# Pair-product scoring: one VectorE instruction instead of two for the rows of a quad, with TensorE's transposes moved ahead of its scores

**Profiler page.** The page is one execution under the profiler, slowest core; times in us unless marked ns, Lnnn a source line. Parts: engine busy times, 40 slices in busy tenths (PEclk is TensorE's granted clock), DMA queues, the critical chain, the costliest instruction groups (busy, mean ns, idle before and its releaser), DMA issues.

```text
span 908.8 us, 19677 instructions
## 1 busy us (share of the span) xinstructions
PE 734.3 (81%) x7433; PEld 289.2 (32%) x7433; DVE 881.1 (97%) x292; ACT 646.5 (71%) x1713; POOL 817.6 (90%) x350
## 2 busy tenths in 40 slices
PE   3777888888788897888889888789887877988983
PEld 1222333333333333333333333333333333333331
DVE  5879899999999999999999999999999999999997
ACT  2448577687776778777767777777777767778676
POOL 5878899999999999999999999999999999999981
PEclk9969899999999999999999999999999999999997
DMA  7999632122112212212211221221221121122530
GB/s 47 103 221 194 142 51 39 22 41 40 30 34 40 34 27 40 41 26 38 41 27 34 40 38 27 40 40 21 40 41 30 34 40 30 31 40 41 170 74 15
DMA packets 40396, 47.92 MB, mean 53 GB/s; under 512 B 19305, under 2 KB 32194, under 8 KB 40386
## 3 DMA queue, kind: packets, MB, share of 16 engines
q0 software_dynamic: 9984, 25.36, 18.3%
q1 hardware_dynamic: 30402, 22.43, 11.8%
HBM read 42.96 MB, written 17.48 MB: 67 GB/s over the span
## 4 chain that ended last, share of the span: by engine, by line
DVE 58%; issue 29%; DMA 5%; POOL 3%; PE 2%; SPq 1%; DVEq 1%; ACT 1%
DVE pairs L378 58%; DMA gathered<-_L_rec_person_embed_dram,near_persons 3%; DMA sum_rows<-sums 2%; PE score L473 1%; POOL pairs L314 1%; SPq L220 1%; POOL gathered L293 1%; DVEq L383 0%; DVEq L373 0%; POOL firsts L299 0%; DVE all_sums L401 0%; SPq L232 0%; PE members L454 0%; DMA raw_rows<-in_r_group_dram 0%; PE score L466 0%
## 5 line engine op out<-in xcount | busy, mean ns | idle before, releaser
L378 DVE TENSOR_TENSOR pairs<-members,ringed 128x3008 f32<-128x3008 f32 (+3 forms) x256 | 862.7, 3445 | 16.6 <-ACT ringed L537 9.8
L314 POOL TENSOR_TENSOR pairs<-ringed 128x2256 f32<-128x2256 f32 (+3 forms) x128 | 609.9, 4784 | 10.9 <-ACT ringed L537 6.3
L473 PE MATMUL score<-pairs,weights 128*32 128x376 f32 x6144 | 553.4, 507 | 55.0 <-ACT gates L562 43.6
L473 PEld LDWEIGHTS score<-pairs,weights 128*32 128x32 f32 x6144 | 191.7, 114 | 337.4 <-issue 313.2
L578 ACT ACTIVATE hidden<-score,bias 128x1128 f32<-128x1128 f32 x127 | 152.6, 1202 | 132.5 <-PE score L473 112.9
L544 ACT ACTIVATE pairs<-ringed 128x47 f32<-128x47 f32 x1024 | 244.6, 330 | 0.0
L454 PE MATMUL members<-ident,gathered 128*128 128x128 f32 (+1 forms) x512 | 130.1, 306 | 101.0 <-DVE pairs L378 85.3
L293 POOL DMA_INDIRECT gathered<-table,near_persons x168 | 161.0, 958 | 42.6 <-issue 39.9
L454 PEld LDWEIGHTS members<-ident,gathered 128*128 128x128 f32 (+1 forms) x512 | 71.4, 139 | 225.9 <-issue 99.6
L580 ACT COPY sums<-score 128x1128 f32<-128x1128 f32 x127 | 138.9, 1093 | 0.0
L562 ACT ACTIVATE gates<-score,bias 128x1128 f32<-128x1128 f32 x31 | 37.2, 1201 | 94.2 <-PE score L466 94.2
(11 more groups left out here) (50 smaller groups left out, 28.0 us busy)
## 6 DMA issues: line engine op xcount, KB each, us to landing
table<-_L_rec_person_embed_dram SPq DMA_DIRECT2D x12, 1040.0 KB
gathered<-table,near_persons POOLq DMA_INDIRECT x168, 3.7
sum_rows<-sums SPq DMA_DIRECT2D x124, 17.6 KB
gate_rows<-gates SPq DMA_DIRECT2D x31, 70.5 KB
all_gates<-gate_rows SPq DMA_DIRECT2D x1, 1692.0 KB, 8.4
all_sums<-sum_rows SPq DMA_DIRECT2D x1, 1692.0 KB, 12.1
all_gates<-gate_rows SPq DMA_DIRECT2D x1, 493.5 KB, 4.5
all_sums<-sum_rows SPq DMA_DIRECT2D x1, 493.5 KB, 6.0
```

The costliest lines, as they stand in the source:

```text
L314: nc.gpsimd.tensor_tensor(rows_of(q % 2, k0, ROWS + 1 - k0), repeated(ringed[:, q, :, 1:G], ROWS + 1 - k0), ring_from(q, k0, ROWS + 1 - k0 ...
L378: nc.vector.tensor_tensor(rows_of(q % 2, k0, nk), repeated(here[:, :, 1:G], nk), ring_from(q, k0, nk), ALU.mult).then_inc(done, 1)
L473: last = nc.tensor.matmul(score[CT * t:CT * (t + 1), q % 2, s, 0:SEG], weights[:, c, :], pairs[:, q % 2, c, t, s * SEG:(s + 1) * SEG], sta ...
```

**Starting point.**

| | before |
|---|---|
| median of 3 runs | 916.76 us (916.06 to 925.92) |
| the profiled execution's own time | 910.58 us |
| span of its profile | 908.8 us |
| VectorE busy | 881.1 us (97%) |
| GpSimd busy | 817.6 us (90%) |
| TensorE matmul busy | 734.3 us (81%) |
| ScalarE busy | 646.5 us (71%) |
| mean granted TensorE clock | 0.955 of full speed |

**Task.**

```python
first = jnp.sum(first_embed[group][..., 0], axis=1)      # group: (512, 48)
v = person_embed[group]                                  # (512, 48, 256)
iu, ju = np.triu_indices(48, k=1)                        # 1128 pairs
e = v[:, iu, :] * v[:, ju, :]
h = sigmoid(einsum('bpd,dh->bph', e, W1) + b1)           # HID = 30
a = sigmoid(einsum('bph,ho->bpo', h, W2) + b2)[..., 0]
second = einsum('bpd,bp,d->b', e, softmax(a, axis=1), p)
return sigmoid(first + second) * 2.0 - 1.0
```

**Patch.** In every quad but the very last one of the kernel, VectorE's two multiplications (8 rows, then the other 8 or 9) become one over all its rows, and the semaphore between them is raised no more. TensorE, which scored the first segment while the second multiplication ran, now waits for the one multiplication, transposes the quad after next, and then scores the three segments one behind the other.

```diff
+                        parts = ((1, rows_dve(n, q), s_edve),)
+                        if is_last_quad(n, q):
+                            parts = ((1, SEG_ROWS, s_first_seg), (1 + SEG_ROWS, rows_dve(n, q) - SEG_ROWS, s_edve))
-                        for k0, nk, done in ((1, SEG_ROWS, s_first_seg), (1 + SEG_ROWS, rows_dve(n, q) - SEG_ROWS, s_edve)):
+                        for k0, nk, done in parts:
                             nc.vector.tensor_tensor(rows_of(q % 2, k0, nk), repeated(here[:, :, 1:G], nk),
                                                     ring_from(q, k0, nk), ALU.mult).then_inc(done, 1)
...
-                        pe.wait_ge(s_first_seg, STEP_QUADS * n + q + 1)
-                        scored = [make_scores(q, 0)]
-                        pe.wait_ge(s_edve, STEP_QUADS * n + q + 1)
-                        if not beyond(n, q + 2):
-                            transpose_quad((q + 2) % STEP_QUADS, n + 1 if q < 2 else n + 2)
+                        if is_last_quad(n, q):
+                            pe.wait_ge(s_first_seg, 1)
+                            scored = [make_scores(q, 0)]
+                            pe.wait_ge(s_edve, STEP_QUADS * n + q + 1)
+                        else:
+                            pe.wait_ge(s_edve, STEP_QUADS * n + q + 1)
+                            if not beyond(n, q + 2):
+                                transpose_quad((q + 2) % STEP_QUADS, n + 1 if q < 2 else n + 2)
+                            scored = [make_scores(q, 0)]
                         scored.append(make_scores(q, 1))
```

**Estimate beforehand.** VectorE looked like the limit, but GpSimd, at the same period, was taken to hold it. An early gain of perhaps 1 us, against a small loss of 0.1 us a step or so, gave 919 us, range 907 to 942.

**Outcome.** The kernel now needs 1.8% more time.

The changed kernel takes 930.08 us (median of 4 runs, 927.41 to 935.55) against 916.5 us (median of 4 runs) for the kernel before. The ratio is 1.018, with a 95% interval of 1.014 to 1.022: slower, by 13.6 us. (A ratio is estimated from the single runs, so its third figure can differ from the quotient of the medians.) Its profiled execution took 928.76 us, its span is 927.0 us. The profiled execution of the kernel before was quicker than those four (910.58 us), so the two spans lie 18.2 us apart, more than the medians; what follows accounts for the 18.2.

The account below looks back on a forecast made before the run.

Parts of the forecast that it names:

- A fixed part of each instruction is saved: VectorE's multiplications: one instruction fewer gains 0.05 to 0.08 us per quad, 6 to 10 us if VectorE alone set the pace.
- GpSimd has the same period: GpSimd steps in 26.83 us without visible wait, so a faster VectorE is held by scores needing GpSimd's rows.
- Behind quad 0 the way through the gates to quad 1's scores: From VectorE's end of q = 0 to quad 1 scored: 12.1 us becomes 13.5, against 13.4 until VectorE wants the buffer.
- In most quads there is room.: TensorE's first segment, about 1.4 us, now comes behind VectorE; in most quads there is room, through q = 0 little.
- The strongest way to the slower side: Half clock falls into q = 0, delays the gates by 1.5 us more, VectorE waits in most steps: about 955 us.

**Why the change made the kernel slower, and the prediction came out low.**

The main cause: TensorE's first segment of scores (1.4 us) ran beside VectorE before and came behind it with the change, and with that the stretches of half clock (1.2 GHz) that TensorE is granted lost their slack, and they came twice as often. From the last quad of the third step on VectorE had no wait before; now it waits 20.7 us for scores. That is the bulk of the 18.2 us that the profiled span grew, with 2.2 us more in the early steps and about 4.7 us given back by the merged instruction. With VectorE's two instructions kept and TensorE alone changed (it waits for both, transposes, and only then scores three segments), the kernel is at 1.014 (1.010 to 1.018) of the kernel before. With VectorE's one instruction kept and 16 matmuls run beside it in place of the first segment's, it is at 1.000 (0.997 to 1.003). With the change whole, but extra matmuls in TensorE's idle gaps ahead of quads 3, 0 and 1 that keep its clock at 1.00, it is at 1.006 (1.003 to 1.008) in place of 1.018 (1.014 to 1.022), and its step at 26.6 us in place of 27.07 and more.

The prediction said 919 us, within 907 to 942, and a small loss as the likeliest; 930.08 us were measured. The side and the range held, the size did not: 2.2 us were forecast as lost and 13.6 are. A time within 1% had been given a chance of 0.5, and over 1% slower, as it came, 0.4. That the range held is owed to its width and not to the sum. Point by point:

- A fixed part of each instruction is saved, 0.05 to 0.08 us a quad: this holds. With the one instruction kept and TensorE's matmuls run beside it as before, stretches without a wait run at 6.63 us a quad against 6.69, 59 ns. The Trainium skill, in "Vector Engine (DVE) Microarchitecture Reference", section 5.2, under "Rate slope and fixed cost", has about 75 ns per instruction after queue overlap and 1.04 ns per column; the trace agrees on the slope (391 ns for 376) and shows somewhat less for the fixed part, 59 ns.
- GpSimd has the same period, 26.83 us, and holds VectorE to it: right in the main, a little too strong, and by another path. In that same kernel, with one instruction and TensorE's matmuls beside it, GpSimd stepped in 26.66 us, where the kernel before takes 26.75 us a step on the mean: about 0.1 us to spare. VectorE, free to run at 26.52, drew ahead of it, and what held it was not GpSimd's rows but its gathers, for which TensorE stood idle up to 3.44 us. VectorE lost 4.3 us behind three of these idle times, with half clock after each, and 5.3 us to the half clock in nine other steps, 0.59 us each. So the gain did not reach the end, as forecast.
- Behind quad 0 the way through the gates to quad 1's scores grows from 12.1 to 13.5 us, just at VectorE's 13.4, and costs 0.1 us a step: the path was right, and a little shorter: from the start of quad 0's transposes (505.99) to the end of quad 1's scores (519.27) it takes about 13.3 us. At full clock VectorE does not wait there in the changed kernel.
- "In most quads there is room." This is the step that failed. It was reckoned at full clock, though the row of 5.69 us for quad 3 stood beside it. Quad 3's transposes and three segments take 6.6 us with their half-clock part; VectorE's quad 0, one row shorter than the others, takes 6.42. That is a wait of 0.48 us in 24 steps, 11.4 us. In the five steps in which quad 3 ran at full clock VectorE has no wait behind it, so the room was there at full clock, as reckoned. Before, the first of the three segments was done early: with the same half clock the scores of quad 3 were read from 469.02 on, and VectorE ended quad 0 only at about 470.
- The strongest way to the slower side was that the half clock falls into quad 0 and delays the gates, so that VectorE waits 1.5 us more in most steps, 955 us. The mechanism is real, in quad 1 in place of quad 0 and with 1.8 us, but in five steps of 29: 9.0 us. So 11.4 and 9.0 us stand where the sum had 0.1 us a step, 3 us.

The granted clock in the changed kernel is 0.923 on the mean where it was 0.955. Of the rows of 48 score matmuls from 124 to 900 us, 28 are stretched to about 5.7 us in the changed kernel's timeline (23 times quad 3, 5 times quad 1) and 14, to 5.3 to 5.7 us, in that of before. With TensorE alone changed they are 28 too, so the doubling goes with TensorE's new order. In these rows the half clock comes after TensorE stood idle, 1.73 us ahead of quad 3 or 1.57 us ahead of quad 1, but not after every such gap: at 527.43 quad 3 follows 1.73 us as well and takes 4.00. With the gaps ahead of quads 3, 0 and 1 filled it stayed at 1.00 from 124 to 864 us. The Trainium skill says in "TensorE: Matmul & The Clock Gate", Part 1, that the array's clock is set by how busy it has been recently; by that rule filler matmuls raise the clock. The trace agrees: from 374 to 619 us it is 0.94 without them, 0.98 with filler ahead of quads 2, 3 and 0 and the gap ahead of quad 1 left open, 1.00 with filler ahead of quads 3, 0 and 1.

What stays open: why the half clock came twice as often with the change, why it picks quad 3 in most steps and quad 1 in five, and how the half clock can hold its place in the loop. The early steps' 2.2 us were not looked into. That the half clock costs the kernel before nothing is read from one trace, at a mean clock of 0.955: others of its executions, on one chip, went from a span of 907.6 us at 0.955 to 916.5 us at 0.948, and no trace of those is kept.

**What to carry to other kernels.**

When a split instruction lets another engine start early, its price is a few tens of ns (59 here) and its worth is the slack behind it; reckon that slack with the slowest row of the follower, not with its usual one. Here 4.00 us stood beside 5.69 us in the same timeline, and only the longer one decides whether the next user of the buffer waits. And two engines that both show no gap are not both at their limit: the one that is held can hide a little speed in its records, here GpSimd about 0.1 us a step.

**What the runs showed of the hardware.**

- Filling TensorE's idle time with useless matmuls took back most of the loss, but only when the gap behind the gates was filled as well. With filler ahead of quads 2, 3 and 0 the half clock moved to the gap of 1.57 us left ahead of quad 1, and the kernel was at 1.019 of the kernel before; with filler ahead of quads 3, 0 and 1 it was at 1.006.
- The half clock can keep its place in a loop: with TensorE alone changed it stood in quad 3 (scores of 5.69 us at 525.77 and 553.05), and the step was 27.28 us within 0.01 from 231 to 886 us. With VectorE's one instruction and matmuls beside it, it stood in quad 0 for nine steps of about 27.18 us and then went back to quad 3.
- The transfers between 30 and 120 us ran at 173 GB/s in four of the profiles and at 152 in the two with filler matmuls, which were also on other chips; which of the two made it is not shown. The kernel before took 914.3, 916.5, 919.9 and 920.4 us in different sessions, so only ratios against the kernel before on the same chip compare.
